# Filler products in the empty product slots of the first and the last body of a two-layer transformer kernel

**Profile.** How to read it: one execution, slowest core, us unless ns; L and a number is a source line. 1 busy time by engine, 2 the same in 40 slices (tenths; PEclk the granted TensorE clock), 3 DMA queues, 4 the chain that set the end, 5 groups by cost and what they waited for, 6 DMA issues and landing times.

```text
span 832.5 us, 28218 instructions
## 1 busy us (share of the span) xinstructions
PE 731.2 (88%) x13019; PEld 554.2 (67%) x13019; DVE 518.0 (62%) x1081; ACT 357.1 (43%) x593; POOL 52.1 (6%) x107
## 2 busy tenths in 40 slices
PE   4877777999889998999889997999899998979695
PEld 2744555677757876677757775787757775756565
DVE  5657647866567647866677646855677746943430
ACT  4233223553444533663354533662454443633252
POOL 1010000000110001000100011000100011000100
PEclk9898859999999999999999999999999999999798
DMA  7000000000000000000000000000000000000000
GB/s 231 2 15 1 2 17 3 1 2 3 4 1 26 3 4 3 26 1 4 4 1 26 3 4 2 26 2 4 4 0 26 3 4 3 13 2 2 2 13 14
DMA packets 13495, 10.54 MB, mean 13 GB/s; under 512 B 753, under 2 KB 12097, under 8 KB 13377
## 3 DMA queue, kind: packets, MB, share of 16 engines
q1 hardware_dynamic: 13376, 8.74, 3.5%
HBM read 6.64 MB, written 2.10 MB: 10 GB/s over the span
## 4 chain that ended last, share of the span: by engine, by line
PE 56%; DVE 32%; ACT 4%; issue 3%; POOL 2%; SPq 1%; DMA 1%; DVEq 0%; ACTq 0%; POOLq 0%
PE bank L1194 4%; PE bank L1205 4%; DVE rope_c L799 3%; PE bank L1198 3%; PE bank L1195 3%; PE bank L947 3%; PE quad L1052 3%; PE bank L1175 3%; PE bank L1011 2%; DVE x L701 2%; DVE shared L643 2%; PE quad L1088 2%; DVE q_amax L633 2%; PE bank L964 2%; DVE ln_st L687 2%
## 5 line engine op out<-in xcount | busy, mean ns | idle before, releaser
L1194 PE MATMUL bank<-hid_f,hh_T 128*128 128x512 f32 x256 | 110.0, 430 | 0.0
L1198 PE MATMUL bank<-hid_f,hh_T 128*128 128x512 f32 x256 | 100.7, 393 | 0.0
L1195 PE MATMUL bank<-hid_f,hh_T 128*128 128x512 f32 x256 | 100.3, 392 | 0.0
L786 DVE TENSOR_REDUCE max_w<-quad 128x16 f32<-128x1536 f32 x32 | 56.2, 1757 | 41.6 <-PE quad L1065 41.6
L1194 PEld LDWEIGHTS bank<-hid_f,hh_T 128*128 128x128 f32 x256 | 48.1, 188 | 12.8
L1198 PEld LDWEIGHTS bank<-hid_f,hh_T 128*128 128x128 f32 x256 | 48.0, 188 | 11.4
L1195 PEld LDWEIGHTS bank<-hid_f,hh_T 128*128 128x128 f32 x256 | 48.2, 188 | 9.3
L431 POOL TENSOR_TENSOR ln_ve<-ln_mv,eps 128x4 f32<-128x4 f32 (+1 forms) x40 | 7.9, 199 | 733.0 <-DVE ln_mv L692 733.0
L825 DVE TENSOR_TENSOR hid_f<-shared,hid_f 128x512 fp32r<-128x512 f32 x64 | 43.4, 687 | 11.7 <-ACT hid_f L567 10.9
L558 ACT ACTIVATE hh_nat<-quad 128x1920 f32<-128x1920 f32 x16 | 28.3, 1771 | 39.2 <-PE quad L1111 39.2
L590 ACT ACTIVATE shared<-bank,s_cols 128x512 f32<-128x512 f32 x32 | 21.8, 683 | 45.4 <-PE bank L1198 45.4
(11 more groups left out here) (223 smaller groups left out, 1675.8 us busy)
## 6 DMA issues: line engine op xcount, KB each, us to landing
x_in<-in_L_attn_X_dram SPq DMA_DIRECT2D x8, 256.0 KB, 2.9
hh_nat<-in_L_ffn_h_w_dram SPq DMA_DIRECT2D x2, 1024.0 KB
out_dram<-x_out SPq DMA_DIRECT2D x8, 256.0 KB, 2.4
shared_w<-in_L_ffn_w_w_dram SPq DMA_DIRECT2D x2, 256.0 KB
cst<-in_consts_dram SPq DMA_DIRECT2D x1, 436.0 KB, 3.3
x<-in_L_ffn_w_w_dram SPq DMA_DIRECT2D x1, 256.0 KB
yT_w<-in_L_attn_w_attn_dram SPq DMA_DIRECT2D x1, 192.0 KB, 2.5
shared_w<-in_L_ffn_w_down_dram SPq DMA_DIRECT2D x1, 176.0 KB, 2.4
```

What stands on the lines that cost most here:

```text
L786: dve.tensor_reduce(max_w[:, t, :, :], by_head(quad).rearrange("p r m k n -> p r m (k n)"), AX.X, ALU.max, negate=True).then_inc(v["max"], 1)
L1194: pe.matmul(ps, w[:, 0, k, :], x[:, 0, k, :], start=(k == 0), stop=False)
L1195: pe.matmul(ps, w[:, 1, k, :], x[:, 0, k, :], start=False, stop=False)
L1198: last = pe.matmul(ps, w[:, 0, k, :], x[:, 1, k, :], start=False, stop=(k == NK - 1))
```

**Old kernel.**

- Median of 3 runs: 836.06 us (832.43 to 836.61)
- Profiled execution: 834.3 us, span 832.5 us
- Busy in the span: TensorE, VectorE, ScalarE, GpSimd: 88%, 62%, 43%, 6%
- Chain that ended last: TensorE, VectorE, ScalarE: 56%, 32%, 4%
- Mean granted TensorE clock (1 is full): 0.967
- One filler product, recorded: 379 ns

**Computes.**

```python
x = _layernorm(x + _L0_attn_ref(...))  # a: causal linear attention, 16 heads of 8: K V^T, cumsum over tokens, Q
x = _layernorm(x + _L0_ffn_ref(...))   # a: gated FFN, 352 hidden, inputs and weights quantised blockwise to FP4
x = _layernorm(x + _L1_attn_ref(...))  # b: rotary softmax attention, window of 64
x = _layernorm(x + _L1_ffn_ref(...))   # c, d: gated FFN with two 512x512 GELU layers, ternary weights
```

**Change tried.** For sixteen entries of body 0 (twelve of c_hidden and four of d_hidden) and six of body 7 (four of a_scores, two of a_values), whose batch does not exist, TensorE now runs one call of `fill`, four products, 88 in all. They wait for nothing and write PSUM banks C0 (body 0) and A0 (body 7). The other engines have no such step.

```diff
+        STOOD_IN = {(-1, "c_hidden"), (-1, "d_hidden"), (B, "a_scores"), (B, "a_values")}
+
         def body(steps, i):
             for shift, name, *which in ORDER:
                 idx = i + shift
                 early = idx == 1 and (name, *which) in IN_PROLOGUE
                 if name in steps and not early and not (idx >= B or idx < (name[0] == "a")):
                     steps[name](idx, *which)
+                elif "stand_in" in steps and (idx, name) in STOOD_IN:
+                    steps["stand_in"](idx)
...
+            def stand_in(idx):
+                fill(bank[C0 if idx < 0 else A0])
+
...
-                     "f_quad": f_quad, "f_ffn": f_ffn}
+                     "f_quad": f_quad, "f_ffn": f_ffn, "stand_in": stand_in}
```

**Predicted.** TensorE runs in program order, mostly waiting for VectorE or ScalarE; fillers are free only as far as they fit such waits. 6.7 - 1.1 + 0.4 + 2.5 - 2.5 = +6.0 us gave 842 us, range 834.5 to 847.5.

**Effect.** Slower: a run takes 0.63% more time than it did.

The changed kernel took 840.33 us (median of 20 runs, 835.02 to 844.64), the kernel before 834.58 us (median of 20, 831.55 to 839.21). The ratio is 1.0063, with a 95% interval of 1.0049 to 1.0077. The profiled execution has a span of 839.1 us beside 832.5.

The account below looks back on a forecast made before the run.

Parts of the forecast that it names:

- the eleven filler calls ahead of b_turn: Body 0: forty-four fillers of 0.22 us overfill a 2.98 us gap, so b_turn, on the chain, starts 6.7 us later.
- The return up to the rotary transposes: Body 0, transposes and projection behind the fillers: the clock stays up and 1.1 us of chain come back.
- The four calls among the maxima: Body 0: they overfill waits of about 0.8 us, together 0.4 us, and win back 2.5 us, half the low clock's cost.
- the net 2.1 of the forecast: Body 0, calls among the maxima: 0.4 us of overfilled waits set against 2.5 us won back by the clock.
- Body 7: Six calls overfill waits of 0.96, 1.56 and 0.26 us: 0.8 + 0.2 + 1.5 = 2.5 us, all on the chain.
- The rival of the forecast: Body 0: clock holds through 125 us, two 1.8 us issue gaps close; 836 us, no change; chance within 0.5%: 0.27.

**Why the prediction was right in the total and wrong in two of its terms.**

The forecast was 842 us, 6.0 more than before; measured were 840.33 us, 5.75 more than the 834.58 of the same series.

**The main cause, as forecast: the eleven filler calls ahead of b_turn, the transposes of x, in body 0.** TensorE worked through its list in order, and 44 fillers that wait for nothing took 9.5 us where the wait was 2.98 us. The transposes start 6.4 us after their input is complete, where they started 0.06 us after it before; 6.7 had been forecast. With these eleven calls alone the kernel took 841.3 us, 0.78% more (0.44% to 1.12%); with eight fillers in each call the transposes came 15.9 us late and the kernel was 1.75% slower; with one filler in each, 2.4 us that fit the wait, they were not late. The slope between four and eight, 9.5 us for 44 fillers, is 0.216 us for each product of 512 columns at a clock of 1.00, the higher of the two levels (2.4 GHz). The Trainium skill, page "TensorE: Matmul & The Clock Gate", section "Wait — 56ns, not 53.3ns?", gives 215.7 ns from start to start for such a product on a warm array; the trace agrees.

**The return up to the rotary transposes: right.** 1.1 us were forecast at the transposes and the projection, which run at full clock behind the fillers (the projection in 1.99 us instead of 3.78). From b_turn to b_turnqk, the transposes of q and k, it took 7.08 us in the changed kernel and 8.30 and 7.90 in two traces of the kernel before: 1.2 and 0.8 us.

**The four calls among the maxima: the step that failed.** They were said to cost 0.4 us, in waits of about 0.8 us (the trace of before has 0.83, 0.83, none and 0.33 us at the four places), and to win back 2.5 us by holding the clock, half of the 5 us that the low clock was said to cost the chain up to 125 us. They do hold it: with the five later calls of body 0 alone (these four and the one ahead of b_turnqk) the granted clock was 1.00 from 96 to 128 us, where the kernel before had 0.57 from 104 to 112. But the full clock is worth 1.9 us here, and only at the end. From b_turnm, the transposes of the maxima, to the second call of b_score, the score products, it took 5.43 us at 1.00, and 7.35 us at 0.59 to 0.61 in each of three traces without new fillers in body 0. From b_turnqk to b_turnm nothing is won: 23.36 us, against 22.02 to 23.47 in those three. In that part, between 99 and 119 us, the chain of the kernel before holds 3.5 us of VectorE's maxima, 2.4 us of ScalarE's work and 3.6 us of gaps in which TensorE waits for nothing that the trace shows.

Nor did the changed kernel need the four calls for it. With the eleven calls ahead of b_turn alone the clock fell to 0.50 from 113 to 121 us, but was full again from 123, and b_turnm to the second b_score took the same 5.43 us. From b_turn to the second b_score it is 35.95 us with the eleven alone and 35.99 with all; the kernel before had 39.12 in one trace and 37.27 in another, whose clock fell to 0.55 between 112 and 120 us instead. Without the eleven, the five later calls have 37.19 us there, and the kernel took 834.46 us against 833.7, a ratio of 1.0011 (0.9987 to 1.0036); that leaves room for a gain of 1.1 us, not for the net 2.1 of the forecast. So body 0 loses 3.2 or 5.1 us (42.41 against 39.18 and 37.33), by the trace of before that one takes. That the total came out near is in part luck: 1.9 us against the one trace and 0.5 against the other did come back behind b_turnqk, about where 2.1 had been booked, but not by the calls that it was booked to.

**Body 7: 2.5 us forecast, 1.8 us measured.** The places were right, 0.6 us at b_turnqk (0.8 forecast) and 1.2 at the calls between the four steps of b_max, the scores for the maxima (1.5 forecast), and nothing behind b_turnqk, where 0.2 had been forecast. From b_turn to b_turnm, the transposes of the maxima, two traces of the kernel before took 24.4 us, and both kernels with fillers in this body 26.2. What the forecast did not reckon with is that the clock here can also be low: of four kernels with new fillers in body 0 alone one took 24.4 us and three 26.4 to 27.6, with the clock down to 0.5 in part of it. Whether the kernel before ever loses the clock here is not shown; by these figures the fillers would then cost it less than 1.8 us, or nothing. With the six calls alone the kernel took 0.47% more (0.23% to 0.72%), of which the trace explains 1.8 us, 0.2%; the rest is open. The ratios of the three parts (1.0078 for the eleven calls, 1.0011 for the five and 1.0047 for the six) do not add up to the 1.0063 of the whole either, and how the whole is shared between the two bodies is not settled to better than about 2 us.

**The rival of the forecast did not come.** It had the clock hold through 125 us and the two gaps of 1.8 us close in which TensorE waits for nothing that the trace shows, for 836 us. The clock did hold to 120 us (1.00, and 0.79 from 120 to 128), but it was not worth the 5 us. The gaps moved instead: 1.78 and 1.80 us in the kernel before, 1.21 and 1.99 in the changed one, the first of them now within the value products. With eight fillers in each of the eleven calls, one gap of 1.33 us is left and the way from b_turnqk to the second b_score took 26.21 us; that is one trace, so that fillers can close such a gap is neither shown nor excluded.

**What to carry to other kernels.**

A filler in an in-order queue costs what it overhangs the wait that it stands in, product by product; size it by that wait, which the timeline gives in brackets, and not by the work that stands in the same place in other rounds of the loop. A clock that is held is worth only what the chain spends on TensorE behind it: here 0.8 to 1.2 us ahead of the rotary work and 1.9 us at most behind the maxima, for 6.4 us of delay. And a part-by-part account of changes below half a per cent needs more than one trace of the kernel before, since the clock falls at other places from run to run.

**What was not expected.**

- Short fillers moved the low clock instead of removing it, in the one trace of them. With 2.4 us of fillers ahead of b_turn the projection ran at full clock in 1.99 us, but the transposes of q and k, 6 us later and after a wait of 2.56 us, took 2.55 us instead of 1.53, at a granted clock of 0.50, and the kernel did not gain (ratio 1.0022, 0.9993 to 1.0050). Behind 44 fillers the same wait of 2.56 us was followed by the same transposes in 1.53 us.
- The same kernel, twice traced, had granted clocks of 0.57 and 1.00 from 104 to 112 us. The Trainium skill, page "TensorE: Matmul & The Clock Gate", section "What's actually happening", calls the number of products that run at the low clock at the start of a kernel run-variable; these two traces show such a variation about 100 us into the program.
- The prologue, up to the input of b_turn, ended between 85.9 and 90.0 us in the eight traces, whatever the change: a spread of 4.1 us, nearly as large as the effect measured.
